# A fused attention and experts block: lead of ten steps, transfers in turns behind the rows, the norm weight on the tokens, copies ahead of a step

## The diff under test

- LEAD goes from 9 to 10.
- Stacks and later weights are all issued by SyncE, one item behind each unit's rows, in the order of BEHIND_ROWS; ScalarE issues none. Five experts in place of four are fetched at the start.
- The norm weight g is multiplied onto the turned tokens (two kinds, shared and routed) and no longer onto W1, so an expert's weights take four operations of POOL in place of five; POOL does two a unit in place of three.
- POOL joins maxima per tile as soon as that tile's two are there.
- A quad's last tile is weighed ahead of the scores of its step, and o is copied ahead of both exponentials of that step. Weighing stays one tile a step to the end; the five tiles left are laid around the turned rows, the routing product and the first up product.
- gated and outs lie in the memory of the stacks; the routing curve follows the first gelu.

```diff
-LEAD = 9
+LEAD = 10
-CAUGHT_UP = LAST_STEP - 3
+LAST_TILES = (2, 1, 2)
 def weighed(s):
-    if s <= CAUGHT_UP:
-        return max(0, s - WEIGH_FROM)
-    return min(CAUGHT_UP - WEIGH_FROM + 2 * (s - CAUGHT_UP), TILES * QUADS - 2)
+    return max(0, s - WEIGH_FROM)
-COPY_O_BEHIND = 2 * STEPS + STEPS
+COPY_O_AT = WEIGH_FROM + TILES - 1
-FETCHED_EARLY, W_BEFORE, W_EACH = 4, 6, 3
-
-LOADED_EARLY = 4
+FETCHED_EARLY, W_BEFORE, W_EACH = 5, 6, 2
+
+BEHIND_ROWS = [("stack", 2), ("stack", 3), ("expert", 5), ("stack", 4), ("stack", 5), ("stack", 6), ("stack", 7),
+               ("expert", 6), ("expert", 7), ("expert", 8), ("expert", 9)]
...
-        W_STEPS = 5
+        W_STEPS = 4
...
+            behind_rows(0)
             for u in range(1, UNITS):
                 send_rows(sp, u)
-                if u < PAIRS - LOADED_EARLY:
-                    load_stacks(sp, LOADED_EARLY + u)
-                elif u < PAIRS - LOADED_EARLY + EXPERTS - FETCHED_EARLY:
-                    fetch(FETCHED_EARLY + u - PAIRS + LOADED_EARLY)
+                behind_rows(u)
...
                 if i == 0:
-                    last = G.tensor_scalar(high, raw, weight, 1.0, ALU.mult, ALU.mult)
+                    last = G.tensor_scalar(high, raw, 1.0, 1.0, ALU.mult, ALU.mult)
                 elif i == 1:
-                    last = G.tensor_scalar(raw, raw, weight, 1.0, ALU.mult, ALU.mult)
+                    last = G.tensor_tensor(low, raw, high.bitcast(F32), ALU.subtract)
...
-                pool.wait_ge(slot_read, STEPS * (u + 1))
...
-                for a in range(2):
-                    for t in range(GTILES):
+                for t in range(GTILES):
+
+                    pool.wait_ge(slot_read, STEPS * u + GTILES + t + 1)
+                    for a in range(2):
...
-            act.wait_ge(ones_set, 2)
-            act.wait_ge(q_out, 16 * PARTS)
-            act.wait_ge(k_out, 16 * PARTS)
-            for p in range(BUILT, LOADED_EARLY + 1):
-                load_stacks(act, p)
             for s in range(STEPS * UNITS):
                 u, d = divmod(s, STEPS)
+                if s >= COPY_O_AT and (s - COPY_O_AT) % (2 * STEPS) == 0:
+                    copy_o((s - COPY_O_AT) // (2 * STEPS))
                 for a in range(2):
...
-                    if a == 0 and s >= COPY_O_BEHIND and (s - COPY_O_BEHIND) % (2 * STEPS) == 0:
-                        copy_o((s - COPY_O_BEHIND) // (2 * STEPS))
...
+            def high_rows(kind):
+                held(V.tensor_scalar(rT_high[:, kind, 0:QUERIES], rT[:, 0:QUERIES], column("g", kind), 1.0, ALU.mult, ALU.mult),
+                     slot_read, ROWS_ITEM + 1).then_inc(high_ready, 1)
...
             for s in range(STEPS * UNITS):
+
+                tiles = range(weighed(s), weighed(s + 1))
+                ahead = [i for i in tiles if i % TILES == TILES - 1]
+                for i in ahead:
+                    weigh(i)
                 if s + LEAD < STEPS * UNITS:
                     scores(s + LEAD)
                 elif s in TURNED_AT:
                     turned_item(TURNED_AT[s])
                 shifted(s)
-                for i in range(weighed(s), weighed(s + 1)):
-                    weigh(i)
+                if s == LAST_STEP:
+                    pe.wait_ge(slot_read, ROWS_ITEM - SLOTS + 1)
+                    turn_rows(0, slots[ROWS_ITEM % SLOTS][:, 0, :]).then_inc(s1_full, 1)
+                for i in tiles:
+                    if i not in ahead:
+                        weigh(i)
...
-            pe.wait_ge(slot_read, ROWS_ITEM - SLOTS + 1)
-            turn_rows(0, slots[ROWS_ITEM % SLOTS][:, 0, :]).then_inc(s1_full, 1)
+
+            first, second, third = LAST_TILES
+            for i in range(TILES * QUADS - third - second - first, TILES * QUADS - third - second):
+                weigh(i)
             pe.wait_ge(slot_read, ROWS_ITEM + 1)
             route_rows(0, slots[ROUTE_ITEM % SLOTS][:, 0, :]).then_inc(s1_full, 1)
+            for i in range(TILES * QUADS - third - second, TILES * QUADS - third):
+                weigh(i)
             up(0)
-            for i in range(weighed(LAST_STEP + 1), TILES * QUADS):
+            for i in range(TILES * QUADS - third, TILES * QUADS):
                 weigh(i)
```

More of the change, by code:

```diff
@@ L246, in transformer_block @@
         rT = sb("rT", [P, SHARE], F32)
-        rT_high = sb("rT_high", [P, SHARE], F32R)
-        rT_low = sb("rT_low", [P, SHARE], F32R)
+        rT_high = sb("rT_high", [P, 2, SHARE], F32R)
+        rT_low = sb("rT_low", [P, 2, SHARE], F32R)
         route = sb("route", [P, 6, GTILES, E_ROUTED], F32)
@@ L254, in transformer_block @@
         acc = sb("acc", [P, SHARE], F32)
-        gated = sb("gated", [P, SHARE], F32)
-        outs = sb("outs", [P, OWN, D], F32)
+        gated = sb("gated", [P, SHARE], F32, at=stacks_at + E_ROUTED * SHARE * 4)
+        outs = sb("outs", [P, OWN, D], F32, at=stacks_at + (E_ROUTED + 1) * SHARE * 4)
         hid = sb("hid", [P, 2, HCH, SHARE], F32, at=probs_at)
@@ L425, in _, with behind_rows @@
             sp.wait_ge(k_out, 16 * PARTS)
+            def behind_rows(u):
+                if u < len(BEHIND_ROWS):
+                    what, which = BEHIND_ROWS[u]
+                    if what == "stack":
+                        load_stacks(sp, which)
+                    else:
+                        fetch(which)
+            behind_rows(0)
             for u in range(1, UNITS):
                 send_rows(sp, u)
-                if u < PAIRS - LOADED_EARLY:
-                    load_stacks(sp, LOADED_EARLY + u)
-                elif u < PAIRS - LOADED_EARLY + EXPERTS - FETCHED_EARLY:
-                    fetch(FETCHED_EARLY + u - PAIRS + LOADED_EARLY)
+                behind_rows(u)
             for g in range(GROUPS):
@@ L484, in split_w @@
                 e, i = divmod(n, W_STEPS)
-                weight = column("g", 0 if e < E_SHARED else 1)
                 raw, high, low = (w[:, e, :] for w in (w1_raw, w1_high, w1_low))
@@ L491, in split_w @@
                 if i == 0:
-                    last = G.tensor_scalar(high, raw, weight, 1.0, ALU.mult, ALU.mult)
+                    last = G.tensor_scalar(high, raw, 1.0, 1.0, ALU.mult, ALU.mult)
                 elif i == 1:
-                    last = G.tensor_scalar(raw, raw, weight, 1.0, ALU.mult, ALU.mult)
+                    last = G.tensor_tensor(low, raw, high.bitcast(F32), ALU.subtract)
                 elif i == 2:
-                    last = G.tensor_tensor(low, raw, high.bitcast(F32), ALU.subtract)
-                elif i == 3:
                     last = G.tensor_scalar(high2, raw2, 1.0, 1.0, ALU.mult, ALU.mult)
@@ L621, in take_rows @@
                 held(nc.scalar.copy(rT[:, QUERIES:SHARE], misc[:, 0:QUERIES]), rt_full, 1).then_inc(rT_ready, 1)
-                held(nc.scalar.copy(rT_high[:, QUERIES:SHARE], rT[:, QUERIES:SHARE]), rT_ready, 1).then_inc(high_ready, 1)
+                for kind in range(2):
+                    held(A(rT_high[:, kind, QUERIES:SHARE], rT[:, QUERIES:SHARE], ACT.Identity, scale=column("g", kind)),
+                         rT_ready, 1).then_inc(high_ready, 1)
             def curve_scores(g):
@@ L642, in _ @@
                          ).then_inc(exp_done, 1)
-                    if a == 0 and s >= COPY_O_BEHIND and (s - COPY_O_BEHIND) % (2 * STEPS) == 0:
-                        copy_o((s - COPY_O_BEHIND) // (2 * STEPS))
-            curve_scores(0)
             for n, (e, lo, size) in enumerate(FFN):
@@ L654, in _ @@
                              up_full, HCH * n + k + 1).then_inc(gelu_done, 1)
+                    if (n, k) == (0, 0):
+                        curve_scores(0)
                     if k > 0 and not (n in EASED and k - 1 == EASED_CHUNK):
@@ L850, in take_rows, with low_rows @@
                      ).then_inc(slot_read, 1)
-                held(V.tensor_scalar(rT_high[:, 0:QUERIES], rT[:, 0:QUERIES], 1.0, 1.0, ALU.mult, ALU.mult), slot_read, ROWS_ITEM + 1
-                     ).then_inc(high_ready, 1)
-            def split_rows(g):
+            def high_rows(kind):
+                held(V.tensor_scalar(rT_high[:, kind, 0:QUERIES], rT[:, 0:QUERIES], column("g", kind), 1.0, ALU.mult, ALU.mult),
+                     slot_read, ROWS_ITEM + 1).then_inc(high_ready, 1)
+            def low_rows(g, kind):
                 cs = slice(g * QUERIES, (g + 1) * QUERIES)
-                held(V.tensor_tensor(rT_low[:, cs], rT[:, cs], rT_high[:, cs].bitcast(F32), ALU.subtract), high_ready, g + 1
-                     ).then_inc(rT_split, 1)
+                held(V.scalar_tensor_tensor(rT_low[:, kind, cs], rT[:, cs], column("g", kind), rT_high[:, kind, cs].bitcast(F32),
+                                            ALU.mult, ALU.subtract), high_ready, 2 * g + kind + 1).then_inc(rT_split, 1)
             rt = lambda i: route[:, i, :, :]
@@ L931, in _ @@
             take_rows()
-            split_rows(0)
+            high_rows(0)
+            low_rows(0, 0)
             take_scores(0)
+            high_rows(1)
```

(13 more changed lines are left out.)

## The program it belongs to

```python
x = x + attn(layernorm(x))       # 16 heads of 8, T = 1024 keys, softmax over the keys (D = 128)
h = layernorm(x)                 # the same tokens, without weights
xs = rmsnorm(h) * g_shared       # 2 shared experts, all tokens
xr = rmsnorm(h) * g_routed       # 8 routed experts, top 2 of them by gate
expert = lambda x, e: gelu(x @ W1[e] + b1[e]) @ W2[e] + b2[e]      # 128 -> 512 -> 128
scores = sigmoid(h @ centroids)
out = x + h + sum(expert(xs, e) for e in shared) \
        + sum(topk_gate(scores)[e] * expert(xr, e) for e in routed)
```

## The kernel as it stood

| | before |
|---|---|
| time, median of 3 runs | 206.72 us (206.17 to 206.83) |
| the profiled execution | 206.57 us, its span 204.8 us |
| PE busy | 182.3 us, 89% |
| DVE busy | 152.0 us, 74% |
| ScalarE (ACT) busy | 135.5 us, 66% |
| GpSimd (POOL) busy | 98.3 us, 48% |
| granted TensorE clock, mean of a core | 0.818 to 0.833 |

### One profiled run, no edit

The page is one execution under the profiler, slowest core; times in us unless marked ns, Lnnn a source line. Parts: engine busy times, 40 slices in busy tenths (PEclk is TensorE's granted clock), DMA queues, the critical chain, the costliest instruction groups (busy, mean ns, idle before and its releaser), DMA issues.

```text
span 204.8 us, 4322 instructions; the slowest of 8 cores (201.2 to 204.8 us)
## 1 busy us (share of the span) xinstructions
PE 182.3 (89%) x1423; PEld 100.9 (49%) x1423; DVE 152.0 (74%) x289; ACT 135.5 (66%) x287; POOL 98.3 (48%) x189
## 2 busy tenths in 40 slices
PE   6599960999995999999999988799899999999993
PEld 2263210333331233323333421378799998889992
DVE  2778990699894698989899660348896996679995
ACT  2266500788883688888888684467577879786870
POOL 7378585188558577777778220000322340025530
PEclk9998886588886588888888886768888888999999
DMA  4899433112324322340000000000500000500001
GB/s 107 227 319 301 126 107 84 38 7 55 74 89 105 103 52 54 104 106 0 4 2 0 4 0 3 0 2 2 208 0 0 6 2 2 205 0 3 0 7 45
DMA packets 18077, 13.07 MB, mean 64 GB/s; under 512 B 9896, under 2 KB 14088, under 8 KB 18056
## 3 DMA queue, kind: packets, MB, share of 16 engines
q1 hardware_dynamic: 17732, 11.92, 21.0%
q10 hardware_dynamic: 324, 0.88, 1.4%
HBM read 10.72 MB, written 2.05 MB: 62 GB/s over the span
## 4 chain that ended last, share of the span: by engine, by line
PE 67%; DMA 8%; DVE 7%; ACT 5%; issue 5%; SPq 3%; POOL 2%; POOLq 0%; DVEq 0%; ACTq 0%
PE o_ps L1119 18%; PE slot L1087 8%; PE ring L1103 8%; PE slot L1160 5%; DMA stacks<-mparts 5%; PE slot L1163 4%; PE slot L1162 4%; PE ring L1202 4%; PE ring L1204 4%; PE ring L1205 4%; ACT probs L641 3%; SPq L383 3%; DMA x_res<-x 2%; POOL negmax L512 2%; DMA w_raw<-w 2%
## 5 line engine op out<-in xcount | busy, mean ns | idle before, releaser
L641 ACT ACTIVATE probs<-ring 128x512 f32<-128x512 f32 x128 | 69.6, 597 | 33.4 <-PE ring L1103 33.2
L767 DVE TENSOR_REDUCE halfmax<-slot 128x2 f32<-128x1024 f32 x64 | 77.7, 1225 | 18.3 <-PE slot L1087 15.3
L1119 PE MATMUL o_ps<-probs,vst 128*32 128x256 f32 x512 | 48.9, 462 | 3.5 <-ACT probs L641 3.5
L938 DVE TENSOR_TENSOR hid_low<-hid,hid_high 128x256 fp32r<-128x256 f32 (+1 forms) x68 | 37.2, 571 | 10.6 <-ACT hid_high L656 10.6
L653 ACT ACTIVATE hid<-slot,given 128x256 f32<-128x256 f32 (+1 forms) x68 | 32.2, 514 | 10.5 <-PE slot L1163 10.2
L1103 PE MATMUL ring<-stacks 64*128 64x256 bf16 x256 | 29.5, 314 | 8.8 <-DMA stacks<-mparts 8.8
L1087 PE MATMUL slot<-stacks 64*128 64x512 bf16 x128 | 29.0, 449 | 0.1
L1103 PEld LDWEIGHTS ring<-stacks 64*128 64x128 bf16 x256 | 15.8, 102 | 19.6 <-issue 14.1
L512 POOL TENSOR_SCALAR negmax<-halfmax 128x1 f32<-128x1 f32 x64 | 17.1, 288 | 16.3 <-DVE halfmax L767 16.3
L544 POOL TENSOR_TENSOR acc<-acc,gated 128x256 f32<-128x256 f32 (+1 forms) x11 | 10.4, 943 | 28.8 <-DVE gated L961 28.8
L1202 PE MATMUL ring<-hid_high,w_high 128*128 128x256 f32 (+1 forms) x68 | 22.2, 326 | 1.2 <-DVE hid_low L938 1.1
(11 more groups left out here) (151 smaller groups left out, 233.2 us busy)
## 6 DMA issues: line engine op xcount, KB each, us to landing
w_raw<-w SPq DMA_DIRECT2D x20, 256.0 KB, 3.1
gate_in<-gates_scr SPq DMA_DIRECT2D x2, 640.0 KB, 4.9
stacks<-mparts SPq DMA_DIRECT2D x64, 0.5 KB, 2.0
stacks<-scr ACTq DMA_DIRECT2D x6, 144.0 KB
stacks<-scr SPq DMA_DIRECT2D x6, 144.0 KB
picks_in<-picks SPq DMA_DIRECT2D x1, 768.0 KB, 8.6
gate_in<-gates_scr SPq DMA_DIRECT2D x2, 384.0 KB, 4.6
scr<-k_parts SPq DMA_DIRECT2D x1, 576.0 KB, 3.8
```

Source lines behind the costliest of these rows:

```text
L641: held(A(probs[:, u % PROBS_RING, 2 * d + a, :], ring[m % 3][:, :], ACT.Exp, scale=SCALE), s2_full, m + 1).then_inc(exp_done, 1)
L767: held(V.tensor_reduce(halfmax[:, u % MAX_RING, :, tile, of_keys], slots[n % SLOTS][:, :, :], AX.X, ALU.max, negate=True), s1_full, n + 1) ...
L938: ins = V.tensor_tensor(hid_low[:, n % 2, k, 0:size], hid[:, n % 2, k, 0:size], hid_high[:, n % 2, k, 0:size].bitcast(F32), ALU.subtract). ...
L1119: last = mm(o_ps[VCOLS * h:VCOLS * (h + 1), 0:QUERIES], vst[:, c, head, :], probs[:, u % PROBS_RING, c // 2 * 2 + a, at], start=(c == 0), ...
```

## Forecast, written ahead of the run

PE was taken to bound attention. Gains for start, clock, second hole, copies and tiles summed to 13.8 us, net 10.8 us after losses in the experts' stage and transfers; 196.0 us was predicted, from 192 to 201.

## Measured

Change in run time: -5.9%.

| | before | after |
|---|---|---|
| time, median | 206.44 us (205.69 to 206.83) | 194.66 us (193.74 to 195.29) |
| ratio to before | | 0.9405, 95% interval 0.9358 to 0.9451 |
| span of the profiled core | 204.8 us | 193.1 us |
| first shifted scores, median core | 34.75 us | 30.45 us |
| first up product of the experts, median core | 130.7 us | 118.4 us |

The change made the kernel 11.8 us faster. All of it, and a little more (12.3 us), is there when the first up product starts; from there to the end a median core takes 72.6 us before and 73.2 after. In two executions of the kernel after, two cores each were granted a clock of 0.99 to 1.0 and ended at 176 to 179 us; the time is that of the slowest core all the same.

A forecast was written before the change was run, and what follows sets the result against it.

The forecast's parts named there:

- the two waits: PE's waits for rows at the start and behind 54 us: 5.2 and 1.5 us, then 4.6 us, to be gained.
- the copies: In attention, copying o ahead of the step's exponentials, last tile weighed first: seven quads give 2 us.
- the end of attention: Tiles laid into the waits around the turned rows give 0.5 us.
- what was taken off for losses: About 2 us if the experts' late clock rise keeps its time; perhaps 1 us for weights and stack loads sent ahead.
- The first wait: At the start, rows sent ahead of stack loads let PE start near 30.4 us, not 35.6: 5.2 us, plus 1.5 clock.
- The second wait: Behind 54 us POOL waits for expert 4's weights; early fetch and four splitting operations give 4.6 us, clock included.
- The other microsecond: Weights ahead of the stores and stack loads ahead of later rows may cost 1 us.
- The way to a slower kernel: Rows queued behind stack loads come late in early units: four waits, 7 us each, give 209 us; slower 0.04.

## Looking back

### Why the forecast of 196 us held, and which of its terms did not

The kernel went from 206.44 to 194.66 us, ratio 0.9405 (0.9358 to 0.9451); 196.0 was forecast, from 192 to 201. The total came out near, but by a sum whose terms were partly wrong and made up for each other: the two waits and the copies were put too high by some 6 us, the end of attention and what was taken off for losses were wrong the other way by nearly as much. That it came within 1.3 us is luck in part.

**Main cause.** PE, which bounds attention, has the same work and 10.5 us less idle time. The largest part of the gain is the transfer schedule: put alone into the old kernel (row transfers ahead of every stack load, all on one queue, five experts early) it gave 7.0 us of the 13.3 that the whole change gave on that chip, ratio 0.966 (0.960 to 0.972). The second part is the end of attention: with the old end put back into the new kernel it took 197.89 us in place of 193.68 (on two chips of the same clock, with 206.75 and 206.96 us for the kernel before), 4.2 us more. A lead of nine in place of ten cost 1.1 us, a third splitting operation a unit 0.4 us. Together 12.7 of 13.3, so no large part seems to be left without a run. The tally is rough: the first figure was taken on the old kernel and the others on the new one, and the interval of the first alone is from 5.8 to 8.3 us.

**The first wait: right, its size somewhat too large.** The forecast said that the first rows took 7.47 us to land because stack loads of ScalarE's queue were under way, and that they would land near 30 us if sent ahead. With the loads sent behind the rows on SyncE's queue, and nothing else changed, the last piece landed in 3.2 us, PE began at 29.9 us, and the kernel was 4.8 us faster (195.02 beside 199.82, on a chip at a higher clock). The forecast had reckoned 5.2 us for the start and 1.5 us for the clock. The 5.2 us was read on the core that began last; on a median core the first shifted scores moved from 34.75 to 30.45 us, 4.3 us. The Trainium skill, "DMA: Bandwidth & Descriptors", section "Issuing engines are not separate DMA queues", says that transfers of all issuing engines run on the same 16 DMA engines and interleave; by that rule another queue shields nothing, and the trace agrees: rows on SyncE's queue, loads on ScalarE's, 7.47 us for half a kilobyte against a median of 2.0.

**The second wait: right in kind, too large in size.** The forecast said that POOL waits for the weights of expert 4 and so sends the next rows late. The chain of the kernel before has it so:

```profile
55.13 3.10 DMA w_raw<-w
...
59.13 1.07 POOL negmax L512 x4
...
62.64 2.01 DMA stacks<-mparts
```

Fetching expert 4 early, alone, took POOL's wait for weights out of the chain and gave 3.3 us (ratio 0.983, 0.976 to 0.989) where 4.6 was reckoned, on a chip at a higher clock. A wait for rows at the same place stayed: landed at 62.0 us, 3.35 us from issue. The two waits together were put at 5.2 + 1.5 + 4.6 = 11.3 us; the whole schedule alone measured 7.0. Part of the difference is to be seen in that run: with a lead of nine and three splits a unit all eight cores still waited for rows twice, on the slowest one those sent at 27.5 and at 55.6 us, 3.8 and 3.6 us from issue to landing; PE was idle for them 2.2 to 3.5 us in all, against 7.2 to 9.3 in the kernel before.

**The copy: wrong.** Moving the copy of o (attention's result) ahead of the step's exponentials was to give 2 us, 0.3 a quad of eight steps. The difference it started from was also put down wrongly: 10.81 - 10.4 is 0.41 us and not 0.45. A quad takes 10.86 us after and 10.81 before, so nothing was gained. The forecast took the wait on the copy away and did not follow what takes its place: the last tile, now weighed ahead of the scores, puts the shifted scores of that step 0.66 us later, and the first tile of the next quad needs the exponentials of just that step. At a clock of 1.0 cores of the new kernel with the old copy put back took 175.4 to 177.0 us and cores with the new one, on other chips, 175.8 to 176.7. Copy against copy at 0.83 was not run, so that the move is worth nothing there rests on the two lengths of a quad.

**The end of attention: much too small.** It was put at 0.5 us, for tiles in the waits around the turned rows; that weighing no longer catches up was taken as a mere move of three tiles. With the old end put back the kernel took 4.2 us more. In the catching-up steps the second tile needs the exponential of the same step, so PE and ScalarE take turns: 2.28 us a step (112.36, 114.63, 116.91), against 1.11 us in the new kernel (114.33, 115.44). PE was idle 2.4 us of ten, and on some cores the clock then fell, on one to a mean of 0.60 for five microseconds. With the old end, three cores without that fall ended at 193.4 to 194.1 us, three with it at 194.0 to 195.3, and the cores of the new kernel at 190.9 to 191.6: by the medians 2.3 us for the turns and 1.0 for the clock.

**What was to be given back.** The forecast allowed 2 us because the granted clock rises to 1.0 only late. It does rise at nearly the same time in both kernels, between 175 and 178 us (core 4 before, then core 2 after):

```profile
174.00:176.00 2.00, 2.00 (x9) 1.67 (x8) 1.26 (x2) 2.00 (x5) 0.00 (x0) 0.83 0.30 106
176.00:178.00 2.00, 2.00 (x10) 1.65 (x9) 1.81 (x4) 1.01 (x2) 0.00 (x0) 1.00 0.90 315
```

```profile
174.00:176.00 2.00, 2.00 (x13) 1.82 (x12) 1.37 (x1) 0.37 (x1) 1.08 (x1) 0.81 0.04 8
176.00:178.00 2.00, 2.00 (x17) 2.00 (x17) 1.16 (x3) 2.00 (x7) 0.41 (x1) 0.83 0.00 0
178.00:180.00 2.00, 2.00 (x19) 2.00 (x19) 2.00 (x3) 1.40 (x5) 1.45 (x2) 1.00 0.00 0
```

But the experts' stage got only 0.6 us longer on a median core (72.6 to 73.2 us). Before, its first microseconds ran at a reduced clock on five of the eight cores, behind the waits at the end of attention (0.65 from 127 to 137 us on the slowest), and that is gone too. The three cores without this fall took 71.7 to 71.9 us for the stage before, so the late rise alone costs some 1.4 us of the 2. The other microsecond, for stack loads that make later rows late, hardly showed: row transfers of the new kernel took up to 3.0 us on the slowest core and 4.1 on another, but only two of eight cores waited for one, 0.5 and 0.9 us.

**The way to a slower kernel.** Four waits like the first, 7 us each, were said to give 209 us. That sum does not come out: four times 7 us on top of 196 is 224 us, and 209 would be about two of them. No such waits came.

### What to carry to other kernels

Price each idle stretch of PE with the stretch behind it: here the 6 and 7 us behind two waits of the old kernel ran at a mean clock of 0.60 and 0.55 in place of 0.81 on the slowest core, though behind the turns at the end of attention three of eight cores kept 0.81. A small transfer that something waits for is sent ahead of the bulk, whatever queue the bulk is on; and when one bulk load is put into a queue, ask what stands behind it (a fetch of weights put ahead of a stack load made PE wait 1.8 to 3.1 us for the stack, in place of 0 to 0.8). When work that lags is made to catch up, look at what its newest input is: from there on two engines may take turns.

### What the runs showed of the hardware

The same kernel on another chip was granted another clock. With the kernel before the cores' mean was 0.93 to 0.97 on one chip (199.82 us) and mostly 0.815 to 0.84 on the others (206.4 to 207.0 us). The gain there is larger: the new kernel with the old copy was 19.1 us faster, 180.74 against 199.82 (ratio 0.903, 0.8955 to 0.9105), where the early rows and the early fetch of expert 4, each alone in the old kernel, gave 4.8 and 3.3 us. Which part gives the rest at full clock was not tested. The traces show where the time lies: in these two runs PE sat idle for rows 7.4 to 11.9 us a core, in four to nine waits, with POOL's joins and splits ahead of several of them in the chain; in the new kernel with the old copy it was 0 to 1.1 us.

The level of 0.81 lies between the two of 1.2 and 2.4 GHz. The Trainium skill, "TensorE: Matmul & The Clock Gate", section "Seeing it yourself", names a peak-current limit of 13/16 for a die on which three or more cores run dense matmuls. The 0.81 of the rows agrees with it; the chip on which all eight cores ran this work at 0.93 to 1.0 does not, and neither does the rise to 1.0 near 176 us with PE busy 2.00 of 2.00 us, so here the measurement decides. In one execution of the new kernel two cores were at 1.0 and 0.99 while the other two of the same die stayed at 0.84.
